# A vision tower on one core: GpSimd repacks each image's patches ahead of the patch embedding

## The chip, the cores and the metric

The kernel runs on one core of one Trainium2 chip. The metric is the device time of one execution in microseconds. The program is written by hand for five engines, each with its own queue of instructions: TensorE (PE; its weight loads are listed as PEld), VectorE (DVE), ScalarE (ACT), GpSimd (POOL) and SyncE (SP), which starts most of the transfers. The engines wait for each other by semaphores only.

## The reference

`x` holds 64 images of 3 x 176 x 208 in f32. Each is cut into 11 x 13 = 143 patches of 16 x 16 x 3 = 768 values, and each patch is multiplied by a 768 x 128 weight, so that one image gives 143 tokens of 128 values. Two class tokens come in front: 145 tokens an image. Four residual layers follow, cut to their cores here:

```python
h = cat(cls_tok, cat(cls_token, patches @ W.T + b) + pos_emb)
h = h + inner_step_attention(layernorm(h))   # 8 heads of 16, one gradient step on W_e, b_e per image
h = h + silu(sum over 64 maps of table cos/sin(h / (1 + |W|) + B) @ proj)
h = h + layernorm(x + causal_softmax_attention(x))          # x = layernorm(h)
h = h + moe(x), x = layernorm(h)      # attention of 8 heads, layernorm, gate, one of 8 experts a token
```

All is computed in f32.

## The kernel before, in words

The 64 images are worked in 16 chunks of 4 (`IMGS`), 580 tokens each. The stages of three or four neighbouring chunks are interleaved by hand: every engine has a function `body(i)` with 32 ticks, and at each tick it does its part of the back end of chunk i-1 (causal attention and the attention of the expert layer), of the routing of chunk i-2, of the front end of chunk i+1 (inner-step attention) and of the cosine and sine maps of chunk i. After the ticks comes the end of the back end, with its softmax. `body(-1)` to `body(2)` are written out, a loop runs over the middle, and the last ones are written out again without the parts that have nothing left to do. The order in which an engine meets the calls in `body` is the order of its queue, and a wait holds everything behind it on that engine. After the chunks, a last stage runs 44 tiles of 256 tokens through the experts.

**Patches in.** SyncE's `load(m, c)` (L387) brings image m of chunk c into `patches`, which has 96 partitions and two buffers, one for even and one for odd m: partition (q, channel, row in patch) holds 11 image rows of 208 values, shifted by q columns. It is six transfers. The buffer is free when the embedding that read it is done, so `load` waits for `emb{m+2}` of the chunk before (m < 2) or `emb{m-2}` of the same one.

**The embedding.** TensorE's `embed(m, c)` (L1275) waits for the six transfers and runs 8 products, one for each even column k of a patch, that add up in PSUM (`fr`). The weight is `patch_w[:, k]` (96 x 128), the moving operand is

```python
patches[:, m % 2, :, 2 * k:IW - 1:PS]
```

that is 11 x 13 = 143 columns, of which neighbours in a row lie 16 floats apart. In the trace each f32 product is two records, so an embedding is 16 records of line L1281.

**Where the embeddings stand.** Images 0, 1 and 2 of chunk i+2 fill gaps in TensorE's `back_end` of `body(i)`: image 0 after the second scores of the softmax, image 1 after the transposes of its output (L1510) while VectorE normalizes it, image 2 after the transposes of the normalized output (L1266) while ScalarE evicts them (L1064, L1065), ahead of the output product L1519. Image 3 of chunk i+1 stands at tick 1 of `body(i)`, ahead of the transposes of x3. VectorE's `embed_out` at tick 2 adds bias and position.

**VectorE and GpSimd around it.** After L1519, VectorE adds the residual (`y4_stats`), normalizes chunk i's x3 (five L704, `norm_out`) and finishes `t` (five L875, `t_out`); then its loop turns. GpSimd computes the reciprocal deviations of every layer norm with two short operations, `ln` (L501, L504), and some additions: at tick 0 `hb3` (L535), at tick 5 ln1, at tick 8 `hb` (L513), at tick 9 five indirect stores of routed rows (L553), at 11 and 13 lny and ln4, at 14 L544 and ln2; after the ticks `h2` (L529), ln3, `hold` (the copy L524) and ln5. VectorE's normalizations L704 wait for L504.

Of the kernel before, what the change touches and what calls it, by code (L numbers as in the profile page):

```python
# [34 lines left out]
PS = 16  # L35
# [4 lines left out]
IMGS = 4  # L40
# [32 lines left out]

TICKS = 2 * NI
STEP_TICKS = (1, 4, 8, 9, 12, 13, 17, 18, 21, 23, 25, 27)
EMB_PE = tuple(f"emb{m}" for m in range(IMGS))
EMB_DVE = ("cls", "emb01", "emb23")
FRONT_PE = ("h0", "x1T", "zg0", "zg1", "cross", "pT", "qT", "attn", "x2T")
# [47 lines left out]
def vit_tower(nc, x, cls_tok, tok_W, tok_b, tok_cls, tok_pos, W_phi, b_phi, W_e, b_e, W_g, g_bias, W_psi, b_psi,  # L126
# [3 lines left out]
    with ExitStack() as ctx:  # L130
# [48 lines left out]


        patches = sb("patches", [2 * C * PS, 2, PW, IW])
        h0T = sb("h0T", [D, IMGS, N])
        h0_tok = sb("h0_tok", [TT, NT, D])
        hb_tok = h0_tok
# [124 lines left out]
        su_pe = sem("setup_pe")  # L309
        su_act = sem("setup_act")  # L310
        x_loaded = [sem(f"{p}_images_loaded") for p in ("even", "odd")]
        e_pe, e_dve = sem("embed_pe"), sem("embed_dve")
        f_pe, f_act, f_dve, f_pool = sem("front_pe"), sem("front_act"), sem("front_dve"), sem("front_pool")
        t_pe, t_act, t_dve, t_pool = sem("trig_pe"), sem("trig_act"), sem("trig_dve"), sem("trig_pool")
        b_pe, b_act, b_dve, b_pool = sem("back_pe"), sem("back_act"), sem("back_dve"), sem("back_pool")
# [69 lines left out]
        @block.sync  # L385
        def _(sp):
            def load(m, c):  # L387

                if m < 2:
                    need(sp, e_pe, EMB_PE, f"emb{m + 2}", c - 1)  # L390
                else:
                    need(sp, e_pe, EMB_PE, f"emb{m - 2}", c)
                for q in range(2):
                    for ch in range(C):
                        at = C * PS * q + PS * ch
                        sp.dma_start(patches[at:at + PS, m % 2, :, 0:IW - q],
                                     x[IMGS * c + m, ch, :, q:IW].rearrange("(w r) k -> r w k", r=PS)
                                     ).then_inc(x_loaded[m % 2], 16)

            def body(i):  # L400

                for m in range(IMGS):
                    load(m, i + 2)

            with nc.allow_non_contiguous_dma(reason="bias columns, once"):
                for dst, src in first_loads:
                    sp.dma_start(dst, src).then_inc(loaded_e, 16)
            load(0, 0)
            load(1, 0)
            with nc.allow_non_contiguous_dma(reason="bias columns, once"):  # L410
                for dst, src in loads:
                    sp.dma_start(dst, src).then_inc(loaded_w, 16)
            sp.wait_ge(su_dve, ZEROED)
            for dst, src in padded:
                sp.dma_start(dst, src).then_inc(loaded_w, 16)
            load(2, 0)
            load(3, 0)
            for m in range(IMGS):
                load(m, 1)

            with nc.allow_non_contiguous_dma(reason="16 bytes a partition, once"):
                sp.dma_start(b1_cols.rearrange("e p k -> p e k"), b1c[:, :, :]).then_inc(scratch_set, 16)
            sp.wait_ge(su_dve, SU_DVE)
            for a in range(2):
                sp.dma_start(expert_rows[E * REGION + 128 * a:E * REGION + 128 * a + 128],
                             pad_rows[:, :]).then_inc(scratch_set, 16)
            body(0)
            body(1)
            with sp.Fori(2, CHUNKS - 2) as i:
                body(i)  # L430

            def load_tile(k, b, first):

                if not first:
                    sp.wait_ge(tile_mm, k - TB + 1)
                    take_waits(sp, sp_waited)
                    sp.wait_ge(tile_done, k - TB + 1)
                    take_waits(sp, sp_waited)
                sp.wait_ge(tile_at, k + 1)
                take_waits(sp, sp_waited)  # L440
                start = sp.value_load(where_i[0:1, b, 0:1], min_val=0, max_val=E * REGION)
                e = sp.value_load(where_i[0:1, b, 1:2], min_val=0, max_val=E - 1)
                loaded = tile_loaded[b]
                sp.dma_start(tail_w[b][:, 0:FF], W1[bass.ds(e, 1)].rearrange("e d f -> d (e f)")).then_inc(loaded, 16)
                sp.dma_start(tail_w[b][:, FF:].rearrange("p (k d) -> p k d", k=FC),
                             W2[bass.ds(e, 1)].rearrange("e (k p) d -> p (e k) d", p=128)).then_inc(loaded, 16)
                sp.dma_start(tail_b1[b], b1_cols[bass.ds(e, 1)].rearrange("e p k -> p (e k)")).then_inc(loaded, 16)
                sp.dma_start(tail_b2[b], b2[bass.ds(e, 1)].to_broadcast([128, D])).then_inc(loaded, 16)
                if first:
                    sp.wait_ge(routed, 80 * CHUNKS + 16 * 2 * E)  # L450
                sp.dma_start(tail_rows[b], expert_rows[bass.ds(start, MT)].rearrange("(a p) c -> p a c", a=2)
                             ).then_inc(loaded, 16)

            sp.wait_ge(scratch_set, 48)
            for b in range(TB):
                load_tile(b, b, True)
            with sp.Fori(1, TILES // TB) as i:
                for b in range(TB):
                    load_tile(TB * i + b, b, False)
            for b in range(TB):  # L460
                sp.wait_ge(stored[b], 32 * (TILES // TB))

        @block.gpsimd
        def _(pool):
# [42 lines left out]
            def front(tick, c):  # L507
# [8 lines left out]
                if tick == 14:  # L516
                    ln(f_dve, FRONT_DVE, "2", EPS, c, f_pool, FRONT_POOL)

            def hold(c):

                need(pool, f_dve, FRONT_DVE, "ln2", c)
# [26 lines left out]
            def route(tick, c):  # L548
                if tick == 9:
                    need(pool, r_dve, ROUTE_DVE, "run", c)  # L550
                    take_waits(pool, pool_waited)
                    for t in range(NT):
                        nc.gpsimd.indirect_dma_start(  # L553
                            out=expert_rows, out_offset=bass.IndirectOffsetOnAxis(ap=row_index[:, t:t + 1], axis=0),
                            in_=rows[:, t], in_offset=None).then_inc(routed, 16)

            pool.wait_ge(loaded_w, LOADED)
            pool.wait_ge(su_dve, SU_DVE)

            def body(i, fronts=True, trigs=True, backs=True, routes=True):  # L560
                for tick in range(TICKS):
                    if routes:
                        route(tick, i - 2)
                    if backs:
# [5 lines left out]
                    ln(n_dve, NORM_DVE, "3", EPS, i, n_pool, NORM_POOL)  # L570
                if fronts:
                    hold(i + 1)
                if backs:
                    ln(r_dve, ROUTE_DVE, "5", EPS, i - 1, r_pool, ROUTE_POOL)

# [1 line left out]
            body(0, backs=False, routes=False)  # L577
            body(1, routes=False)
            body(2)
            with pool.Fori(3, CHUNKS - 1) as i:  # L580
                body(i)
            body(CHUNKS - 1, fronts=False)
            body(CHUNKS, fronts=False, trigs=False)
            body(CHUNKS + 1, fronts=False, trigs=False, backs=False)


            pool.wait_ge(padded_at, 1)
            for a in range(2):
# [640 lines left out]
        def _(pe):  # L1229
# [45 lines left out]
            def embed(m, c):  # L1275

                if m == 0:
                    need(pe, f_act, FRONT_ACT, "x2Tb", c - 1)
                pe.wait_ge(x_loaded[m % 2], 96 * (2 * c + m // 2 + 1))
                for k in range(PS // 2):  # L1280
                    i = mm(fr[:, m // 2, NPATCH * (m % 2):NPATCH * (m % 2) + NPATCH], patch_w[:, k],  # L1281
                           patches[:, m % 2, :, 2 * k:IW - 1:PS], start=(k == 0), stop=(k == PS // 2 - 1))
                i.then_inc(e_pe, 1)

            def front(tick, c):
# [350 lines left out]
```

## Time and profile before

Three runs took 3063.1 to 3066.4 us, median 3065.7. The profiled execution took 3060.95 us, of which the span from the first to the last instruction is 3059.2.

| what | value |
|---|---|
| span, profiled execution's time | 3059.2 us, 3060.95 us |
| TensorE matmul busy | 2235.1 us (73%) |
| TensorE weight loads | 1478.9 us (48%), beside matmuls |
| VectorE busy | 2028.9 us (66%) |
| ScalarE busy | 1675.9 us (55%) |
| GpSimd busy | 573.6 us (19%), 499 instructions |
| chain that ended last | PE 40%, DVE 21%, issue 13%, ACT 11%, POOL 5%, DMA 5% |
| its line L1281 (embedding) | 6% |
| embedding matmul records, L1281 | 1024 of 426 ns, 265.0 us |
| patch loads, L396 | 384 transfers, 143 KB, 4.4 to 6.0 us to landing |
| VectorE, softmax end: L843, L845 | 0.41 us, 0.82 us |
| ScalarE, eviction of it: L1064, L1065 | 0.56 us, 0.26 us |
| granted TensorE clock, mean | 0.796 |

A row of the timeline gives start and duration in us, engine, line, operation and tiles, how many instructions were merged (x), and in brackets the idle time of the engine before it with what ended it. "issue" is time in which the engine waited for nothing that the profile shows. A granted clock of 1.00 is 2.4 GHz, of 0.50 is 1.2 GHz. Durations of pipelined matmuls overlap, so what counts for a burst is the distance from its start to the next burst's start.

### The profile page before, as it was taken

How to read it: one execution, taken by the hardware profiler on the slowest of the kernel's cores; microseconds unless marked ns; L12 is line 12 of the kernel's file. 1: busy time of each engine (PE TensorE's matmuls, PEld its weight loads, DVE VectorE, ACT ScalarE, POOL GpSimd, SP SyncE). 2: the span in 40 equal slices, each digit the busy share in tenths (PEclk: the TensorE clock that was granted, in tenths of full speed). 3: DMA queues.
4: the chain of work that ended last, by engine and by line, in shares of the span. 5: the costliest groups of instructions: out<-in, count | busy, mean ns of one | idle time of the engine just before them, and what ended most of it. 6: DMA issues, size and time to landing. Idle time of an engine off the chain costs nothing.

```text
span 3059.2 us, 56400 instructions
## 1 busy us (share of the span) xinstructions
PE 2235.1 (73%) x20869; PEld 1478.9 (48%) x20869; DVE 2028.9 (66%) x4750; ACT 1675.9 (55%) x1520; POOL 573.6 (19%) x499
## 2 busy tenths in 40 slices
PE   3678787877787878777777878787878767454776
PEld 3435454545454535454545444454545344334665
DVE  2487787776858585858585868686777865332443
ACT  0276566665656575656574747565666656111332
POOL 0011030302121111212121212030303020103333
PEclk6687887878888787979787878787878868657998
DMA  7412030303030303030303021111301000005564
GB/s 96 51 16 32 13 43 13 43 13 44 13 44 5 45 8 47 9 48 9 48 9 47 9 36 21 27 30 15 42 13 21 1 9 1 8 4 155 156 167 110
DMA packets 159188, 116.34 MB, mean 38 GB/s; under 512 B 39703, under 2 KB 149207, under 8 KB 158928
## 3 DMA queue, kind: packets, MB, share of 16 engines
q1 hardware_dynamic: 143760, 95.97, 20.1%
q0 software_dynamic: 15104, 16.57, 2.0%
q8 instruction: 180, 2.95, 0.5%
q14 instruction: 80, 0.66, 0.1%
q10 hardware_dynamic: 64, 0.20, 0.0%
HBM read 95.64 MB, written 17.74 MB: 37 GB/s over the span
## 4 chain that ended last, share of the span: by engine, by line
PE 40%; DVE 21%; issue 13%; ACT 11%; POOL 5%; DMA 5%; SPq 4%; DVEq 0%; ACTq 0%; POOLq 0%
PE psum L1346 7%; ACT trig_buf L1102 6%; PE psum L1281 6%; DVE kbuf L763 5%; PE psum L1455 5%; PE psum L1469 4%; DVE m L830 3%; POOL rstd L504 3%; DMA trig_buf<-expert_rows 3%; ACT trig_buf L1169 3%; PE psum L1301 2%; PE psum L1570 2%; DVE kbuf L771 2%; PE psum L1266 2%; DVE bn L691 2%
## 5 line engine op out<-in xcount | busy, mean ns | idle before, releaser
L1102 ACT ACTIVATE trig_buf<-kbuf 128x2320 f32<-128x2320 int16 x512 | 1067.7, 2135 | 140.8 <-PE psum L1346 109.1
L1346 PE MATMUL psum<-trig_buf,trig_w 128*32 128x290 f32 x8192 | 689.0, 464 | 140.3 <-ACT trig_buf L1102 94.0
L763 DVE TENSOR_SCALAR kbuf<-x2T,lut_s,lut_b 128x580 int16<-128x580 f32 x1024 | 553.6, 602 | 51.6 <-issue 44.7
L1346 PEld LDWEIGHTS psum<-trig_buf,trig_w 128*32 128x32 f32 x8192 | 236.1, 119 | 445.7 <-ACT trig_buf L1102 189.8
L773 DVE TENSOR_SCALAR kbuf<-kbuf 128x4640 int16<-128x4640 int16 x256 | 350.7, 1370 | 8.8
L1281 PE MATMUL psum<-patches,patch_w 96*128 96x143 f32 x1024 | 265.0, 426 | 50.5 <-DMA patches<-in_x_dram 39.9
L1281 PEld LDWEIGHTS psum<-patches,patch_w 96*128 96x128 f32 x1024 | 229.9, 264 | 83.8 <-DMA patches<-in_x_dram 45.0
L501 POOL TENSOR_SCALAR ve<-mv 116x5 f32<-116x5 f32 x80 | 29.7, 372 | 1166.6 <-DVE mv L696 1166.6
L1169 ACT ACTIVATE trig_buf<-psum 73x1160 f32<-73x1160 f32 (+1 forms) x128 | 145.1, 1134 | 188.4 <-PE psum L1455 188.2
L830 DVE TENSOR_REDUCE m<-psum 73x8 f32<-73x1160 f32 (+1 forms) x128 | 173.7, 1357 | 93.9 <-PE psum L1437 93.9
L1455 PE MATMUL psum<-qk_room 32*73 32x145 f32 (+1 forms) x2048 | 151.9, 439 | 112.5 <-ACT trig_buf L1169 110.0
L771 DVE TENSOR_SCALAR kbuf<-kbuf 128x2320 int16<-128x2320 int16 x256 | 205.4, 802 | 4.1
L1219 ACT ACTIVATE attn_room<-psum,trig_buf 128x256 f32<-128x256 f32 x176 | 78.3, 474 | 222.3 <-PE psum L1579 222.3
L553 POOL DMA_INDIRECT expert_rows<-rows,row_index x80 | 142.3, 1779 | 226.1 <-DVE run L921 188.9
L1455 PEld LDWEIGHTS psum<-qk_room 32*73 32x73 f32 (+1 forms) x2048 | 98.3, 215 | 164.3 <-ACT trig_buf L1169 128.8
L843 DVE RECIPROCAL r<-psum 116x40 f32<-116x40 f32 x16 | 6.5, 408 | 241.1 <-PE psum L1510 241.1
L529 POOL TENSOR_TENSOR h_tok<-h_hold,h_tok 116x640 f32<-116x640 f32 x16 | 27.4, 1712 | 736.5 <-ACT h_tok L1110 736.5
L1469 PE MATMUL psum<-trig_buf,v 73*32 73x145 f32 (+1 forms) x2048 | 138.3, 448 | 20.9 <-ACT trig_buf L1169 20.9
L1064 ACT ACTIVATE xT<-psum 128x464 f32<-128x464 f32 x32 | 17.9, 559 | 246.3 <-PE psum L1266 246.3
L504 POOL TENSOR_TENSOR rstd<-ve,minus_half 116x5 f32<-116x5 f32 x80 | 134.6, 1683 | 6.7
L1442 PE MATMUL psum<-ident,m 73*128 73x73 f32 (+1 forms) x128 | 36.9, 288 | 128.9 <-DVE m L830 128.1
L599 POOL DMA_INDIRECT out_dram<-attn_room,tail_ids x88 | 86.6, 984 | 189.2 <-DVE attn_room L1029 175.3
(281 smaller groups left out, 3459.6 us busy)
## 6 DMA issues: line engine op xcount, KB each, us to landing
patches<-in_x_dram SPq DMA_DIRECT2D x192, 143.0 KB, 4.4
patches<-in_x_dram SPq DMA_DIRECT2D x192, 142.3 KB, 6.0
trig_buf<-in_L_ffn_W_dram SPq DMA_DIRECT2D x88, 256.0 KB, 3.3
trig_buf<-expert_rows SPq DMA_DIRECT2D x44, 258.0 KB, 3.8
trig_buf<-in_L_ffn_b_dram SPq DMA_DIRECT2D x44, 64.0 KB, 3.5
out_dram<-attn_room,tail_ids POOLq DMA_INDIRECT x88, 3.9
expert_rows<-rows,row_index POOLq DMA_INDIRECT x80, 4.4
trig_buf<-b_cols SPq DMA_DIRECT2D x44, 2.0 KB, 3.3
```

What stands on the lines that cost most here:

```text
L504: nc.gpsimd.tensor_tensor(rstd[name][:, :], ve[name][:, :], minus_half[:, :], ALU.pow).then_inc(sem_out, 1)
L553: nc.gpsimd.indirect_dma_start(out=expert_rows, out_offset=bass.IndirectOffsetOnAxis(ap=row_index[:, t:t + 1], axis=0), in_=rows[:, t], in ...
L763: i = v.tensor_scalar(kbuf[:, b, 1, j], x2T[:, :], lut_s[:, n:n + 1], lut_b[:, n:n + 1], ALU.mult, ALU.add)
L771: v.tensor_scalar(kbuf[:, b, 0], kbuf[:, b, 1], float(LUT // 4), None, ALU.add).then_inc(t_dve, 1)
L773: v.tensor_scalar(kbuf[:, b], kbuf[:, b], LUT - 1, None, ALU.bitwise_and).then_inc(t_dve, 1)
L830: v.tensor_reduce(m4[0:n, r % 2, :].rearrange("p (j e) -> p j e", j=NJ)[:, :, HD:HD + 2], bk[0:n, :, 0:2 * N].rearrange("p j (g k) -> p j ...
L1102: a.activation(trig_buf[:, g % 2, cs], kbuf[:, g % KB, cs], ACT.Sin, bias=MINUS_PI, scale=FROM_LUT).then_inc(t_act, 1)
L1169: a.activation(p4[i % 2][0:n, t].rearrange("p j g k -> p j (g k)"), bk[0:n, :, 0:2 * N], ACT.Exp, scale=float(HD) ** -0.5).then_inc(b_act, 1)
L1281: i = mm(fr[:, m // 2, NPATCH * (m % 2):NPATCH * (m % 2) + NPATCH], patch_w[:, k], patches[:, m % 2, :, 2 * k:IW - 1:PS], start=(k == 0), ...
L1346: i = mm(acc_ps[32 * j:32 * j + 32, half, 0:HALF], trig_w[:, at:at + 32], trig_buf[:, g % 2, cs, j, HALF * half:HALF * half + HALF], start ...
L1455: k = mm(bk[0:n, j, N * g:N * g + N], k4T[rows_j, g, at + k0:at + k0 + n], q4T[rows_j, g, at:at + N], start=True, stop=True)
L1469: last = mm(acc_ps[32 * j:32 * j + 32, i % 2, N * g:N * g + N], v4[0:n, t, i, NJ * g + j], p4[i % 2][0:n, t, j, g], start=(t == 0), stop=( ...
```

## The change

A second buffer `packed` is added, of the same two halves: for each of the 8 even columns k it holds the 143 values of a partition side by side. GpSimd gets a function `pack(m, c)`: it waits for the image's transfers and for the embedding that last read this half of `packed`, and copies 96 partitions x 8 x 11 x 13 = 1144 values, read with a step of 16 floats and written in order. `embed` waits for the copy and reads `packed[:, m % 2, k]`; `load` waits for the copy that empties its buffer, and no longer for the embedding. In GpSimd's `body(i)`, image 3 of chunk i+1 is packed at the start of tick 0, images 0 and 1 of chunk i+2 at ticks 4 and 7 (after ln1 and ahead of `hb`), image 2 after `hold` and ahead of ln5; images 0 to 2 of the first chunk ahead of all bodies. GpSimd's loop now ends one chunk earlier, with one more body written out. The area in SBUF that GpSimd's own transfers use for their descriptors is set to 8192 bytes a partition; no size was given before, and the default is 16384.

```diff
+PACK_POOL = tuple(f"pack{m}" for m in range(IMGS))
...
+        packed = sb("packed", [2 * C * PS, 2, PS // 2, NPATCH])
...
             def load(m, c):
                 if m < 2:
-                    need(sp, e_pe, EMB_PE, f"emb{m + 2}", c - 1)
+                    need(sp, p_pool, PACK_POOL, f"pack{m + 2}", c - 1)
                 else:
-                    need(sp, e_pe, EMB_PE, f"emb{m - 2}", c)
+                    need(sp, p_pool, PACK_POOL, f"pack{m - 2}", c)
...
+            def pack(m, c):
+
+                pool.wait_ge(x_loaded[m % 2], 96 * (2 * c + m // 2 + 1))
+                take_waits(pool, pool_waited)
+                if m < 2:
+                    need(pool, e_pe, EMB_PE, f"emb{m + 2}", c - 1)
+                else:
+                    need(pool, e_pe, EMB_PE, f"emb{m - 2}", c)
+                take_waits(pool, pool_waited)
+                nc.gpsimd.tensor_copy(packed[:, m % 2].rearrange("p k (w h) -> p k w h", w=PW),
+                                      patches[:, m % 2].rearrange("p w (h k t) -> p k w h t", k=PS // 2, t=2)[:, :, :, :, 0]
+                                      ).then_inc(p_pool, 1)
...
+            for m in range(3):
+                pack(m, 0)
             pool.wait_ge(loaded_w, LOADED)
             pool.wait_ge(su_dve, SU_DVE)
...
                 for tick in range(TICKS):
+                    if tick == 0 and fronts:
+                        pack(3, i + 1)
+                    for m in range(2):
+                        if embeds and tick == 4 + 3 * m:
+                            pack(m, i + 2)
                     if routes:
                         route(tick, i - 2)
...
                 if fronts:
                     hold(i + 1)
+                if embeds:
+                    pack(2, i + 2)
                 if backs:
                     ln(r_dve, ROUTE_DVE, "5", EPS, i - 1, r_pool, ROUTE_POOL)
...
-                pe.wait_ge(x_loaded[m % 2], 96 * (2 * c + m // 2 + 1))
+                need(pe, p_pool, PACK_POOL, f"pack{m}", c)
                 for k in range(PS // 2):
                     i = mm(fr[:, m // 2, NPATCH * (m % 2):NPATCH * (m % 2) + NPATCH], patch_w[:, k],
-                           patches[:, m % 2, :, 2 * k:IW - 1:PS], start=(k == 0), stop=(k == PS // 2 - 1))
+                           packed[:, m % 2, k], start=(k == 0), stop=(k == PS // 2 - 1))
...
-    nc = _bacc.Bacc("TRN2", target_bir_lowering=False, num_devices=1)
+    nc = _bacc.Bacc("TRN2", target_bir_lowering=False, num_devices=1, dynamic_dma_scratch_size=8192)
```

## Rows read from the trace of the kernel before

**Rows 1.** The chain in order of time, 1140 to 1350 us: start, duration, work

```profile
1174.17 3.88 PE psum L1281 x16
...
1190.06 4.17 PE psum L1281 x16
...
1212.73 1.12 DVE x_room L704 x4
...
1308.14 4.16 PE psum L1281 x16
```

**Rows 2.** Timeline of TensorE, one chunk: start, duration, line, tiles, count, [idle before]

```profile
1178.38 4.06 PE L1281 MATMUL psum<-patches,patch_w 96*128 96x143 f32 x16
...
1182.26 1.27 PE L1519 MATMUL psum<-wo,qk_room 128*116 128x128 f32 x10
...
1188.18 1.88 PE L1346 MATMUL psum<-trig_buf,trig_w 128*32 128x290 f32 x16 [4.65 <-issue]
...
1237.89 1.26 PE L1323 MATMUL psum<-pT,wnew 128*128 128x145 f32 x8 [0.91 <-ACT pT L1081]
...
1239.08 1.19 PE L1346 MATMUL psum<-trig_buf,trig_w 128*32 128x290 f32 x16
...
1332.36 2.38 PE L1510 MATMUL psum<-ident,attn_room 128*116 128x128 f32 x10 [0.53 <-ACT attn_room L1160]
...
1334.54 4.08 PE L1281 MATMUL psum<-patches,patch_w 96*128 96x143 f32 x16
```

**Rows 3.** Short windows of TensorE: stretch, length, busy (records), granted clock, DMA, GB/s

```profile
1174.00:1176.00 2.00, 2.00 (x10) 0.78 0.00 0
...
1190.00:1192.00 2.00, 2.00 (x12) 0.51 1.15 122
...
1308.00:1312.00 4.00, 4.00 (x20) 0.50 0.00 0
```

**Rows 4.** Timeline of GpSimd, steady chunks

```profile
1186.70 1.21 POOL L504 TENSOR_TENSOR rstd<-ve,minus_half 116x5 f32<-116x5 f32 x1
...
1209.53 0.51 POOL L501 TENSOR_SCALAR ve<-mv 116x5 f32<-116x5 f32 x1 [17.92 <-DVE mv L696]
...
1248.10 2.11 POOL L544 TENSOR_TENSOR x_tok<-x_tok,bo_row 116x640 f32<-116x640 f32 x1 [2.77 <-PE psum L1266]
...
1304.55 1.53 POOL L529 TENSOR_TENSOR h_tok<-h_hold,h_tok 116x640 f32<-116x640 f32 x1 [47.03 <-ACT h_tok L1110]
...
1398.10 1.28 POOL L553 DMA_INDIRECT expert_rows<-rows,row_index  x1 [4.04 <-issue]
```

**Rows 5.** Timeline of VectorE, the same chunk

```profile
1187.53 1.36 DVE L704 TENSOR_SCALAR x_tok<-h_tok,mv,rstd 116x128 f32<-116x128 f32 x5
...
1194.99 2.06 DVE L763 TENSOR_SCALAR kbuf<-x2T,lut_s,lut_b 128x580 int16<-128x580 f32 x4 [4.78 <-issue]
...
1200.30 0.46 DVE L780 TENSOR_TENSOR s<-psum,maskA 73x292 f32<-73x292 f32 x1 [0.38 <-PE psum L1375]
...
1212.47 1.37 DVE L704 TENSOR_SCALAR x_room<-h_tok,mv,rstd 116x128 f32<-116x128 f32 x5 [0.50 <-POOL rstd L504]
...
1248.72 3.28 DVE L763 TENSOR_SCALAR kbuf<-x2T,lut_s,lut_b 128x580 int16<-128x580 f32 x4
...
1334.78 0.41 DVE L843 RECIPROCAL r<-psum 116x40 f32<-116x40 f32 x1 [13.98 <-PE psum L1510]
```

**Rows 6.** Timeline of all engines at the second chunk's embedding

```profile
110.07 0.72 POOL L524 COPY h_hold<-h_tok 116x640 f32<-116x640 f32 x1
...
110.22 1.67 DVE L704 TENSOR_SCALAR x_room<-h_tok,mv,rstd 116x128 f32<-116x128 f32 x5 [1.77 <-POOL rstd L504]
...
132.60 0.17 DVE L711 COPY h0T<-addend 128x8 f32<-128x8 f32 x1
...
144.21 0.77 PE L1272 MATMUL psum<-ident,h0T 128*116 128x128 f32 x5
```

**Rows 7.** The chain that ended last, first 260 us

```profile
124.41 11.21 DMA patches<-in_x_dram
```

More of the change, by code:

```diff
@@ L311, in vit_tower @@
         x_loaded = [sem(f"{p}_images_loaded") for p in ("even", "odd")]
-        e_pe, e_dve = sem("embed_pe"), sem("embed_dve")
+        e_pe, e_dve, p_pool = sem("embed_pe"), sem("embed_dve"), sem("patches_packed")
         f_pe, f_act, f_dve, f_pool = sem("front_pe"), sem("front_act"), sem("front_dve"), sem("front_pool")
@@ L555, in route, with body @@
                             in_=rows[:, t], in_offset=None).then_inc(routed, 16)
+            for m in range(3):
+                pack(m, 0)
             pool.wait_ge(loaded_w, LOADED)
             pool.wait_ge(su_dve, SU_DVE)
-            def body(i, fronts=True, trigs=True, backs=True, routes=True):
+            def body(i, embeds=True, fronts=True, trigs=True, backs=True, routes=True):
                 for tick in range(TICKS):
+                    if tick == 0 and fronts:
[3 more added lines that the diff above has]
+                            pack(m, i + 2)
                     if routes:
@@ L579, in _ @@
             body(2)
-            with pool.Fori(3, CHUNKS - 1) as i:
+            with pool.Fori(3, CHUNKS - 2) as i:
                 body(i)
-            body(CHUNKS - 1, fronts=False)
-            body(CHUNKS, fronts=False, trigs=False)
-            body(CHUNKS + 1, fronts=False, trigs=False, backs=False)
+            body(CHUNKS - 2, embeds=False)
+            body(CHUNKS - 1, embeds=False, fronts=False)
+            body(CHUNKS, embeds=False, fronts=False, trigs=False)
+            body(CHUNKS + 1, embeds=False, fronts=False, trigs=False, backs=False)
             pool.wait_ge(padded_at, 1)
```

## The prediction

> **What bounds the kernel now.** I read the page first: no engine is busy all the time, and its chain (part 4) changes engine every few microseconds. So this is a chain of dependences, and a busy share says little. Then the chain in order of time for one steady chunk, 1188.18 to 1348.34 us, about 160 us, repeated for the 13 chunk steps in which all four embeddings run. The reader should look for the embedding line, L1281, in it [rows 1]: the embedding of image 0 (1308.14), of image 1 (1174.17) and of image 3 (1190.06) are on the chain as entries of 3.9 to 4.2 us. Image 2 stands at 1178.38 in TensorE's own timeline [rows 2], between the transposes of `on` and the output product L1519, with no gap behind it: VectorE's residual add waits for L1519, so image 2 is on a path of the same length. Third, the timelines of GpSimd and VectorE, side by side, where the new copies land.
>
> **What an adjoining operand is worth.** An embedding is 8 products, 16 records in the trace. Image 2, at full clock, goes from 1178.38 to 1182.26: 3.88/16 = 0.2425 us a record of 143 columns [rows 2]. A product with an equally large weight (128x128) and 145 adjoining columns, L1323, takes (1239.08 - 1237.89)/8 = 0.149 us [rows 2], so 0.147 for 143. Gain at full clock: 16 x (0.2425 - 0.147) = 1.5 us.
>
> At half clock there is nearly nothing to win. Image 0 runs wholly at 0.50 [rows 3] and takes 4.16/16 = 0.26 us a record [rows 1]; adjoining columns at that clock, L1510, take (1334.54 - 1332.36)/10 = 0.218 for 128 [rows 2], that is 0.244 for 143. Bounds 0 to 0.26 us for the whole image; I take 0. Image 1 starts in the half clock, which rises inside 1174 to 1176 (mean 0.78, so 0.88 us of these two are still at half) [rows 3]. Its first 0.92 us stay, with 3.5 records; the other 12.5 take 0.147. That is 2.75 instead of 3.91: 1.15 us. Behind both images the next inputs are ready in time (VectorE's `on` needs 1.2 us, ScalarE's `onT` 0.8, by the table of the profile). So L1519 ends 2.7 us earlier in each of 13 chunk steps: **-35 us**. TensorE and VectorE both pause for some 4.7 us at the loop's turn [rows 2, 5]; both pauses begin when the work of the step ends, so they move along.
>
> **How long one repacking takes.** The trace has no GpSimd copy with a stride. Lower bound: the adjoining copy L524, 0.72 us for 640 elements [rows 6], so 1.29 us for 1144. Upper bound: the two-operand addition L544, 2.11 us for 640 while VectorE disturbs it [rows 4], so 3.8 us. Nearest: the same operand with the same 64-byte step as TensorE reads it, 0.2425 us for 143 columns, that is 1.70 ns an element; 1144 of them are 1.95 us, and with a tenth more for starting I take **2.15 us**. Since this is the uncertain number, call it D.
>
> The trace bears on a rule here, so it is weighed: the Trainium skill, page "GPSIMD Engine Reference", section "Performance pitfalls for Q7 kernels", says that a read with a byte step over 8 costs about 2.9 cycles an element instead of about 1.9. At the 1.2 GHz of the same page that is an estimate of 2.76 us, and the sum below would be +25 instead of +7. No row here shows a strided GpSimd read.
>
> **Where the copies land.** GpSimd and VectorE disturb each other. L544 starts at 1248.10 and ends at 1250.21; VectorE's four L763 at 1248.72 take 3.28 us instead of 2.06 [rows 4, 5]. At 110.07 the copy L524 (0.72) runs while the normalization L704 starts at 110.22: 1.67 instead of the 1.36 of other L704 [rows 5, 6]. So a copy that starts as GpSimd gets free for it holds L704 back by its length less 0.41 us: D - 0.41 = 1.74.
> - pack1 (tick 7) is queued right behind the two operations of ln1. VectorE's L704 at 1212.47 has waited for just these [0.50 <-POOL rstd, rows 5], and it is on the chain at 1212.73 [rows 1]. The image is there: its load starts after pack3, some 24 us before. So x1 comes 1.74 us late in steps 0 to 13: 14 x 1.74 = **+24 us**. Behind pack1 in GpSimd's queue stands only `hb`, which is wanted at tick 14.
> - pack3 (tick 0) is queued behind ln5, whose second operation ends at 1187.91 [rows 4]. VectorE is in the middle of five L704 (1187.53, 1.36 us) and then makes `t` [rows 5]. Either the copy comes between, and x3, `t` and the loop's turn come 1.74 late, or it waits until VectorE is through, and embedding 3 (now at 1190.06) starts about as late. In the first case VectorE's own slack of 0.38 us at L780 [rows 5] covers a part: 1.36. Steps 1 to 14: 14 x 1.36 = **+19 us**. The gain of embedding 3 itself is behind VectorE and counts nothing.
> - pack0 follows `hb3` and falls into VectorE's pause (4.78 us before L763, rows 5); ln1, next in the queue, runs at 1209.53 after 17.92 us of waiting for VectorE [rows 4]. pack2 stands before ln5, beside the index work of VectorE, after which VectorE idles 13.98 us [rows 5]. Both are hidden; were the cover gone, each would cost up to 1.7 us a step, 23 us.
>
> **Loads and SP.** Images 2 and 3 of a chunk are now loaded after pack0 and pack1, thus far earlier; 0 and 1 are asked for at about the old time or earlier. In a steady chunk no embedding waits for a load, so nothing is won. At the start it is: the second chunk's image 3 waits 11.21 us for its data [rows 7]. Without that, VectorE is next late: it is free at 132.60 [rows 6], 3.5 later by two copies, and the token transposes, at 144.21 now [rows 6], can start at about 137: -7; at the third chunk I take -1.5 by the same reasoning. Against it, in the first chunk images 2 and 3 are waited for and then packed on the path: 2D = +4.3. Together **-4 us**.
>
> **The halved descriptor area.** Ahead of one indirect store of rows, the 35th, GpSimd waits 4.04 us for nothing that the profile shows [rows 4], and again ahead of the 70th. If that is the room for descriptors coming round, half the room makes it two times more. Bounds: 0 (another cause, or hidden) and 2 x 4 = 8; I take **+3**, as GpSimd is some 2 us ahead of VectorE there.
>
> **Sum**: -35 + 24 + 19 - 4 + 3 = **+7 us** on the profiled execution's 3060.95 (span 3059.2 and 1.75 around it). The median of the runs shown is 4.75 above that execution: 3065.7 + 7 = 3072.7, **3073 us**. With D the sum moves by 30 us per microsecond (14 + 14 + 2): no change at D = 1.9.
>
> **Rivals.**
> 1. *The strided copy costs as two operands do.* L529, undisturbed, takes 1.53 us for 640 with two reads an element [rows 4]: D = 2.74, 0.59 more, +18 on the sum: +25, 3091 us. For it: the step of 64 bytes already makes TensorE's read slower. Against: it is one operand. The skill's rule named above ends here.
> 2. *The copy runs at the speed of an adjoining one* (the other side). D = 1.29 gives 7 - 30 x 0.86 = -19: 3047 us. It decides from D below 1.9; place: pack1 against L704. For it: L524. Against: TensorE's slower read of the same data, 0.2425 against 0.147.
> 3. *VectorE gets through.* If L704 is not held back (1.67 against 1.36 is one case), pack1 and pack3 fall off the chain: 7 - 43 = -36, 3030 us. Against: L763 at 1248.72.
> 4. *Pack3 late enough to keep TensorE's clock low.* From 1190 to 1192 the clock is at 0.51, just after the pause at the loop's turn [rows 3]; if TensorE then waits for pack3 and works at half clock for 3 us more: 14 x 2.5 = +35 on the sum, 3108 us.
> 5. *The change does not quicken the products* (the 0.2425 has another cause, such as the 96 partitions): 7 + 35 = 3108 us.
>
> **Chances.** Forecast (D from 1.8 to 2.45, sum -4 to +16) 0.36, of which slower 0.20, same 0.14, faster 0.02. Rival 1: 0.22. Rival 2: 0.20. Rival 3: 0.12. Rival 4: 0.07. Rival 5: 0.03. A measurement of this kernel tells no change from one of about 0.2% (6 us). Slower: 0.20 + 0.22 + 0.07 + 0.03 = 0.52; same 0.14; faster 0.02 + 0.20 + 0.12 = 0.34. The range takes in rivals 1 to 3 and stops short of the last two: 3028 to 3102. The likeliest case's own range is 3062 to 3082.
>
> **What would show it.** Records of L1281 near 0.147 us apart at full clock and still near 0.25 for image 0. The copy's own mean duration, which decides between the forecast and rivals 1 and 2. L704 of x1 lengthened from 1.36 to about 3.1 with pack1 beside it (rival 3: unchanged). The pause of VectorE at the loop's turn starting later relative to L1519. The forecast is wrong if D is under 1.6 or over 2.5, if pack1 or pack3 find VectorE idle, or if the clock falls in stretches where it is now full.

## The result, and the profile after

The changed kernel took 3052.6 us (median of 15 runs, 3041.3 to 3064.8) against 3071.1 us (15 runs of the kernel before beside it): ratio 0.995, 95% interval 0.9934 to 0.9967. That is faster by 0.5%, by this ratio some 15 us, where 7 us slower was forecast. The profiled execution has a span of 3041.1 us, 18.1 less than before.

The page's groups after, for the new copy and for the embedding (line, tiles, count, then busy time and mean ns of one, and the idle time before it):

```profile
L530 POOL COPY packed<-patches 96x1144 f32<-96x1144 f32 x64 | 144.5, 2259 | 92.0 <-DMA patches<-in_x_dram 47.5
...
L1305 PE MATMUL psum<-packed,patch_w 96*128 96x143 f32 x1024 | 209.4, 380 | 90.0 <-POOL packed L530 82.8
```

The copy takes 2.26 us in the mean. The median is 2.15, the value taken for D. A product record takes 380 ns instead of 426.

TensorE at the turn that [rows 2] shows before (L1305 embeds, L1543 is the output product, L1370 the old L1346):

```profile
1171.34 2.14 PE L1305 MATMUL psum<-packed,patch_w 96*128 96x143 f32 x16
1173.32 1.25 PE L1543 MATMUL psum<-wo,qk_room 128*116 128x128 f32 x10
1176.17 1.19 PE L1370 MATMUL psum<-trig_buf,trig_w 128*32 128x290 f32 x16 [1.60 <-ACT trig_buf L1126]
1181.07 4.18 PE L1305 MATMUL psum<-packed,patch_w 96*128 96x143 f32 x16 [3.71 <-POOL packed L530]
```

Embedding 2 fills 1.98 us up to the output product (3.88 before). The pause of 4.65 us behind the output product [rows 2] has shrunk: TensorE goes on after 1.60 us (1.6 to 2.2 in ten turns). The row names ScalarE, but ScalarE is done 1.1 us behind the product in every turn; experiment 3 shows what the rest goes with. Embedding 3 then waits 3.71 us for its copy.

VectorE at the same turn, which paused 4.78 us [rows 5]; L787 is the old L763:

```profile
1178.57 3.30 DVE L728 TENSOR_SCALAR x_tok<-h_tok,mv,rstd 116x128 f32<-116x128 f32 x5
1181.79 1.39 DVE L899 SCALAR_TENSOR_TENSOR rows<-y_tok,rstd,b_row 116x128 f32<-116x128 f32 x5
1183.11 5.12 DVE L787 TENSOR_SCALAR kbuf<-x2T,lut_s,lut_b 128x580 int16<-128x580 f32 x4
...
1204.79 3.15 DVE L728 TENSOR_SCALAR x_room<-h_tok,mv,rstd 116x128 f32<-116x128 f32 x5 [0.50 <-POOL rstd L506]
```

No pause stands in front of L787. Three operations are longer instead: x3's normalization 3.30 (1.36 in [rows 5]), L787 5.12 (2.06), x1's normalization 3.15 (1.36). GpSimd shows what lay beside them:

```profile
1178.87 2.15 POOL L530 COPY packed<-patches 96x1144 f32<-96x1144 f32 x1
1181.95 2.62 POOL L550 TENSOR_TENSOR h_tok<-h_tok,beta_row 116x640 f32<-116x640 f32 x1 [0.94 <-DVE x_tok L728]
1184.53 2.39 POOL L530 COPY packed<-patches 96x1144 f32<-96x1144 f32 x1
...
1204.72 2.10 POOL L530 COPY packed<-patches 96x1144 f32<-96x1144 f32 x1
```

These are pack3, `hb3`, pack0 and pack1. The 2.15 us of pack3 cost x3 1.94 us, the 2.10 us of pack1 cost x1 1.79.

Times of the two kernels behind the end of the output product, mean of the ten turns of the loop, worked out from the timelines:

| what starts | before | after | difference |
|---|---|---|---|
| embedding 3 | 6.15 | 6.50 | +0.35 |
| transposes of x3 | 10.20 | 10.47 | +0.27 |
| ln1 on GpSimd | 25.94 | 26.79 | +0.85 |
| transposes of x1 | 30.30 | 32.91 | +2.61 |
| indirect stores | 42.04 | 44.06 | +2.02 |
| embedding 0 | 124.34 | 126.46 | +2.12 |
| transposes L1510 (L1534) | 148.63 | 149.92 | +1.29 |
| end of the next output product | 160.42 | 158.70 | -1.72 |

So the front end is not earlier in spite of the shorter pause, x1 loses 1.77 at pack1, and embeddings 1 and 2 gain 3.0. Ten turns give 17 of the 18 us; the rest cancels.

### The profile page after: what moved, and what is told of

Its sections match the earlier page's. It is cut to its first block, busy times and chain, and to the rows that moved or that the text cites. A ratio compares the mean times of both kernels' runs of the same rounds, so it can differ in the third digit from the quotient of the medians.

```text
span 3041.1 us, 56661 instructions
## 1 busy us (share of the span) xinstructions
PE 2165.4 (71%) x20869; PEld 1434.5 (47%) x20869; DVE 2152.6 (71%) x4750; ACT 1676.3 (55%) x1520; POOL 718.5 (24%) x563
## 4 chain that ended last, share of the span: by engine, by line
PE 36%; DVE 23%; issue 13%; ACT 11%; POOL 7%; DMA 4%; SPq 3%; DVEq 0%; POOLq 0%; ACTq 0%
DVE kbuf L787 6%; ACT trig_buf L1126 6%; PE psum L1305 6%; PE psum L1370 5%; PE psum L1479 5%; PE psum L1493 4%; POOL rstd L506 3%; DVE m L854 3%; DMA trig_buf<-expert_rows 3%; ACT trig_buf L1193 3%; DVE bn L715 2%; PE psum L1594 2%; DVE kbuf L795 2%; PE psum L1290 2%; DVE x_room L728 2%
## 5 line engine op out<-in xcount | busy, mean ns | idle before, releaser
L1370 PE MATMUL psum<-trig_buf,trig_w 128*32 128x290 f32 x8192 | 689.5, 464 | 133.7 <-ACT trig_buf L1126 127.4
L787 DVE TENSOR_SCALAR kbuf<-x2T,lut_s,lut_b 128x580 int16<-128x580 f32 x1024 | 618.9, 666 | 6.9 <-ACT x2T L1089 6.9
L1370 PEld LDWEIGHTS psum<-trig_buf,trig_w 128*32 128x32 f32 x8192 | 237.7, 120 | 445.1 <-ACT trig_buf L1126 229.4
L1305 PE MATMUL psum<-packed,patch_w 96*128 96x143 f32 x1024 | 209.4, 380 | 90.0 <-POOL packed L530 82.8
L1305 PEld LDWEIGHTS psum<-packed,patch_w 96*128 96x128 f32 x1024 | 196.8, 273 | 104.5 <-POOL packed L530 84.5
L530 POOL COPY packed<-patches 96x1144 f32<-96x1144 f32 x64 | 144.5, 2259 | 92.0 <-DMA patches<-in_x_dram 47.5
```

The costliest lines, as they stand in the source:

```text
L530: nc.gpsimd.tensor_copy(packed[:, m % 2].rearrange("p k (w h) -> p k w h", w=PW), patches[:, m % 2].rearrange("p w (h k t) -> p k w h t", ...
L787: i = v.tensor_scalar(kbuf[:, b, 1, j], x2T[:, :], lut_s[:, n:n + 1], lut_b[:, n:n + 1], ALU.mult, ALU.add)
L1370: i = mm(acc_ps[32 * j:32 * j + 32, half, 0:HALF], trig_w[:, at:at + 32], trig_buf[:, g % 2, cs, j, HALF * half:HALF * half + HALF], start ...
```

## The experiments

**Theory.** At its loop's turn, the jump back to the loop's first instruction, an engine needs instruction packets, which the transfers' view lists as a kind of their own ("instruction", queues q8 and q14). Before, images 3 and 0 are asked for after embeddings 1 and 2, just ahead of the turn, and these packets stand behind them on the same DMA engines: that is the pause. Since the change frees a buffer at the copy, no image flies there. **Rival.** The pauses belong to the place of the code in the loops and have nothing to do with loads.

The share of the DMA engines says when images fly. Windows of the kernel before (the last three columns: TensorE's granted clock; DMA share, the time that the packets took as a share of 16 engines' time, over 1 where packets overlap; GB/s):

```profile
1183.50:1185.50 2.00, 0.04 (x1) 0.00 (x0) 1.81 (x6) 1.27 (x1) 0.00 (x0) 1.00 1.19 132
```

and after, from the end of the output product on, and 8 us later, when image 1 flies, asked for at the end of pack3:

```profile
1174.60:1176.60 2.00, 0.43 (x8) 0.30 (x12) 1.87 (x6) 2.00 (x2) 0.00 (x0) 1.00 0.03 8
...
1182.60:1184.60 2.00, 2.00 (x11) 2.00 (x10) 2.00 (x4) 0.00 (x0) 2.00 (x2) 0.50 1.14 171
```

**1. The loads put back.**

```diff
                     need(sp, p_pool, PACK_POOL, f"pack{m - 2}", c)
+                if m in (0, 3):
+                    take_waits(sp, sp_waited)
+                    need(sp, e_pe, EMB_PE, "emb1" if m else "emb2", c if m else c - 1)
```

> The changed kernel, with the images of even and odd parity asked for as late as before: image 3 also waits for embedding 1 of its own chunk, image 0 of the next chunk also waits for embedding 2. Copies, their places and the adjoining reads stay. Theory (the queue at the turn): the pauses of TensorE and VectorE at the loop's jump back are the engines' own instruction packets, which stand behind the image packets on the same DMA engines. It expects TensorE's pause after the output product to be over 4 us again in the ten loop turns (1.2 to 2.2 in the changed kernel), VectorE's over 3 us (0 there), and the time up by about 10 x 2.2 = 22 us (2.2 is how much later the x3 statistics come in turns with the pause than in the written-out bodies of the kernel before): ratio to the kernel before 1.000 to 1.005 instead of 0.995. Rival (the place of the code): the pauses hang on how the loops of the engines are laid out and how many instructions they hold, not on the loads; pauses stay gone and the ratio stays 0.995.

Measured: 3094.8 us, ratio 1.0073 (1.0051 to 1.0094), 38 us above the change. TensorE's pauses are 3.2 to 4.5 us, VectorE's 5.9 to 6.9, in all ten turns; in two of them, of 3.2 us, ScalarE ends only just before TensorE goes on. The ratio lies above the 1.000 to 1.005 expected. One turn of it, TensorE and then VectorE:

```profile
1044.15 1.73 PE L1373 MATMUL psum<-trig_buf,trig_w 128*32 128x290 f32 x16 [4.45 <-issue]
1049.09 4.18 PE L1308 MATMUL psum<-packed,patch_w 96*128 96x143 f32 x16 [3.21 <-POOL packed L533]
...
1053.23 2.53 DVE L790 TENSOR_SCALAR kbuf<-x2T,lut_s,lut_b 128x580 int16<-128x580 f32 x1 [6.86 <-issue]
```

The rival falls here. But image 3 is late too (its copy starts 7 us behind the output product, 4.3 in the change), so the 38 us are not the pauses' alone.

**2. One image put back.** Image 0 alone waits for embedding 2 (the line of experiment 1 for m = 0).

> The changed kernel with one load moved: image 0 of the next chunk is asked for only after embedding 2, as in the kernel before, so that it flies across the end of the output product; image 3 stays as early as the change made it, and so do the copies. This is the change as the prediction thought it, pauses included. If the pauses' vanishing is what the prediction missed: TensorE's pause back to 3 us or more, VectorE's x3 statistics 1 to 2 us later a turn than in the changed kernel, time 10 to 25 us above it, ratio to the kernel before 0.998 to 1.003. Rival (the late image 3 and not the pauses made loads_in_turn slow): ratio as the changed kernel, 0.994 to 0.996.

Measured: 0.9943 (0.9922 to 0.9965), as the change. TensorE's pause is 1.9 to 2.3 us, of which ScalarE's work takes the first 1.1; VectorE's is 0 to 0.75 us:

```profile
1028.34 1.19 PE L1373 MATMUL psum<-trig_buf,trig_w 128*32 128x290 f32 x16 [1.98 <-ACT trig_buf L1129]
```

The expectation missed, and the windows say where: the product ends at 1026.4, and the image flies only from there.

```profile
1024.40:1026.40 2.00, 1.96 (x18) 1.76 (x16) 0.00 (x0) 1.99 (x2) 0.00 (x0) 1.00 0.03 9
1026.40:1028.40 2.00, 0.06 (x4) 0.07 (x8) 1.88 (x6) 2.00 (x2) 0.00 (x0) 1.00 0.84 184
```

In experiment 1 the DMA share is 1.15 in the 2 us ahead of that point. Here TensorE's packet, the q8 packet of experiment 3, begins 0.9 to 1.2 us ahead of the end of the product and has landed 0.3 us behind it at the latest, so an image that starts there comes too late to hold it. Whether the late image 3 or the pauses weigh more in experiment 1 this run doesn't tell; the next pair does without copies.

**3. No copies, loads away from the turn, and back.** The half descriptor area leaves room for a third patch buffer; images 0 and 2 share one, 1 and 3 have one each.

```diff
-        patches = sb("patches", [2 * C * PS, 2, PW, IW])
+        patches = sb("patches", [2 * C * PS, 3, PW, IW])
...
+                if m == 2:
+                    need(sp, e_pe, EMB_PE, "emb0", c)
+                else:
+                    need(sp, f_pe, FRONT_PE, "h0", c - 1)
```

`h0` is the step of the token transposes. In third_turn image 1 waits for `emb1`, 0 for `emb2` and 3 for `emb3` of the chunk before instead.

> The kernel before with half the descriptor area, and a third patch buffer in the room that this frees (exactly 9152 bytes a partition): images 0 and 2 share one, 1 and 3 have one each, and images 0, 1 and 3 of the next chunk are asked for only once the token transposes of the chunk are made, well behind the loop's turn. No copies; the products read with the 64-byte step. Theory (the queue at the turn): both pauses are gone in the ten loop turns, embedding 3 starts about 3.5 us after the output product instead of 6.1, and the time falls by about 10 x 2.2 = 22 us against the kernel before with half the area: ratio to the kernel before about 0.994 to 0.996. Rival (the place of the code): pauses as before, ratio that of the half area alone, 1.002.

> third_room with its loads back at the turn: image 1 is asked for after embedding 1, image 0 after embedding 2 (both fly across the output product), image 3 of the next chunk after embedding 3. Image 3 of this chunk is there a chunk ahead, as in third_room. Theory (the queue at the turn): TensorE's pause over 3.5 us and VectorE's over 3 us again in the ten loop turns, ratio 0.988 to 0.998. Rival (third_room's gain was image 3 being early, and the pauses hang on the place of the code): ratio 0.977 to 0.981, pauses about 1 us.

> The kernel before with half the descriptor area and nothing else. If the 4 us waits ahead of an indirect store (35th and 70th) are the room coming round, there are four of them, at stores about 17 apart, and each new one costs 2 to 3.6 us: +4 to +7 us, ratio 1.0015 to 1.0025. If they have another cause there are two of them and the time is unchanged.

Measured: third_room 3006.8 us, 0.9786 (0.9758 to 0.9813); with its loads back at the turn 0.9977 (0.9959 to 0.9995); the half area alone 0.9997 (0.9979 to 1.0015). One turn of third_room:

```profile
1164.47 1.19 PE L1347 MATMUL psum<-trig_buf,trig_w 128*32 128x290 f32 x16 [1.02 <-issue]
...
1170.89 2.44 DVE L764 TENSOR_SCALAR kbuf<-x2T,lut_s,lut_b 128x580 int16<-128x580 f32 x4 [0.77 <-issue]
```

and of third_turn:

```profile
1184.23 2.16 PE L1347 MATMUL psum<-trig_buf,trig_w 128*32 128x290 f32 x16 [3.71 <-issue]
...
1191.65 2.06 DVE L764 TENSOR_SCALAR kbuf<-x2T,lut_s,lut_b 128x580 int16<-128x580 f32 x4 [4.46 <-issue]
```

These two differ in nothing but when images are asked for, and image 3 is early in both: 0.0191, 59 us, are the images at the turn (49 us between the two profiled executions, 4.8 of them in each of the ten turns). The rival gave them the same time, so it falls here too. I had expected 22 for both pauses, from VectorE's x3 statistics in written-out bodies; that measure was too small, since in those bodies embedding 3 is late for its image too (it starts 3.4 to 3.7 us behind the product, 1.05 in third_room).

The packets themselves, in the kernel before from 1191.5 to 1193.5, ahead of VectorE's start at 1194.99:

```profile
q1 hardware_dynamic: 120, 0.09, 38.1%
q8 instruction: 1, 0.02, 5.4%
q14 instruction: 1, 0.01, 3.0%
```

Each packet has a start and a duration in the trace. In the turn shown [rows 2] q8's packet begins 0.65 us behind the end of the product and takes 1.74 us; in third_room's turn above it begins 2.16 us ahead of that end and takes 1.31. TensorE goes on 2.25 and 1.88 us after its end. q14's packet begins at +8.79 and at +5.51 and takes 0.95 and 0.46 us, and VectorE goes on 1.71 and 1.48 us after its end. No packet carries an engine's name, but the distance says whose it is: in all 140 loop turns of the fourteen traces of this case TensorE goes on 1.8 to 2.3 us after the end of q8's packet, also where the row names ScalarE, and all 105 pauses of VectorE at a turn that are over 0.3 us end 1.4 to 2.1 us after the end of q14's. So the pauses follow these packets, and images in flight make the packets late. That a packet stands behind image packets on one DMA engine is not shown, as the traces don't name a packet's engine.

**4. The products alone.** The kernel before, and third_room, with an adjoining slice of the patch rows as the moving operand. Nothing is repacked, so both leave out the right pixels: their tokens are not the reference's, and only their time counts.

```diff
-                           patches[:, m % 2, :, 2 * k:IW - 1:PS], start=(k == 0), stop=(k == PS // 2 - 1))
+                           patches[:, m % 2, :, 13 * k:13 * k + 13], start=(k == 0), stop=(k == PS // 2 - 1))
```

> The kernel before, in which the embedding products read 13 adjoining elements of each patch row instead of 13 elements 64 bytes apart; nothing is repacked, so other pixels enter. Loads as before. The prediction's term: embeddings 1 and 2 shorten by 1.15 and 1.5 us on the path, 13 x 2.7 = 35 us, ratio 0.9886; the pauses at the turn stay and move along. Where embedding 0 and 3 gain too (13 x 0.8 more) 0.985. Rival (the products are not quickened, or VectorE is late anyway): 0.998 to 1.0.

> third_room whose products read 13 adjoining elements of each patch row (nothing is repacked, so other pixels enter): both gains without a copy. If the four copies at the end of the step cost nothing in end_held, this is no faster: 0.958 to 0.964. If those copies still cost 1 us a step, it is 0.955 or less.

Measured: 0.9829 (0.9792 to 0.9866) and 0.9604 (0.9577 to 0.9630). In the profiled execution of the first, L1281 to the end of the output product gains 2.8 us a step, the span 32 us; the runs say 52, with 41 as the near end of their interval, where 35 was expected. The second lies in the range expected for copies that cost nothing. VectorE's pauses in products_only grow to 5.5 to 6.8 us, with the images asked for closer to the turn: the DMA share is 0.3 to 0.4 from 3 to 2 us ahead of the product's end, and 1.2 in the kernel before.

**5. All copies where VectorE waits.** pack1, pack3 and the next chunk's pack0 go from ticks 7, 0 and 4 to the end of GpSimd's step, beside pack2 and ahead of ln5. In end_held the load of image 1 also waits for the token transposes.

```diff
                 if embeds:
+                    pack(1, i + 2)
                     pack(2, i + 2)
+                    pack(3, i + 2)
+                if after:
+                    pack(0, i + 3)
...
+                if m == 1:
+                    take_waits(sp, sp_waited)
+                    need(sp, f_pe, FRONT_PE, "h0", c - 1)
```

> The changed kernel with all four copies at the end of GpSimd's step, in front of ln5, where VectorE waits for ScalarE and TensorE: pack1, pack2, pack3 of the next chunk and pack0 of the one behind it. No load is held back, so images 1 and 2 are asked for as pack3 and pack0 end, just ahead of the output product, and fly across the loop's turn. Theory (the queue at the turn): both pauses are back (TensorE over 3 us, VectorE over 4 us), while no copy stands beside VectorE's normalizations: near the kernel with adjoining reads and no copies, ratio 0.980 to 0.988. Rival (the pauses belong to the place of the code, or the gain came from the copies being issued early): no pauses, ratio 0.965 to 0.975.

> As end_natural, and image 1 of the next chunk (with image 2 behind it in SP's queue) is asked for only once the token transposes of this chunk are made, some 20 us behind the output product. Theory (the queue at the turn): no image flies at the turn, TensorE's pause is 1 us or less and VectorE's under 1.1 us as with the third patch buffer, embedding 3 starts within 2 us of the output product; both gains stand together: third_room's 0.979 less the products' 0.017, ratio 0.960 to 0.970, some 2950 to 2980 us. Rival: the same time as end_natural.

Measured: 3011.7 us, 0.9774 (0.9734 to 0.9813), and 2964.9 us, 0.9612 (0.9565 to 0.9658). One turn of end_natural:

```profile
1002.28 1.19 PE L1371 MATMUL psum<-trig_buf,trig_w 128*32 128x290 f32 x16 [1.91 <-ACT trig_buf L1127]
...
1013.63 2.06 DVE L788 TENSOR_SCALAR kbuf<-x2T,lut_s,lut_b 128x580 int16<-128x580 f32 x4 [6.59 <-issue]
```

and of end_held:

```profile
1145.24 1.19 PE L1374 MATMUL psum<-trig_buf,trig_w 128*32 128x290 f32 x16 [1.87 <-ACT trig_buf L1130]
...
1150.79 2.46 DVE L791 TENSOR_SCALAR kbuf<-x2T,lut_s,lut_b 128x580 int16<-128x580 f32 x4 [0.75 <-issue]
```

In end_natural VectorE pauses for 5.5 to 7.4 us, and TensorE, with 1.9 to 2.3, hardly more than in end_held (1.6 to 2.2). Image 1 is asked for as pack3 ends, about with the output product, and image 2 behind it, so TensorE's packet is through and VectorE's is not; in the 2 us from 1009.4 it comes amid image packets whose time exceeds that of the engines:

```profile
q1 hardware_dynamic: 344, 0.26, 114.5%
q14 instruction: 1, 0.01, 3.1%
```

The expectation of a TensorE pause missed; it had the images "just ahead" of the product. The ratio lies between the ranges of theory and rival. In end_held the ratio is as expected, but TensorE's pause is over the 1 us expected, and embedding 3 starts 2.7 to 3.6 us behind the product, not within 2. The one held load is worth 0.016, some 50 us. end_held beats both kernels of the case, by 118 us and, by the ratios, 104, and by the ratios equals third_products, which has no copy: in that place the copies cost nothing that these runs can tell (0.0008, each interval some 0.003 to 0.005 to a side). The two profiled executions are 43 us apart, all the same. 26 of these are five turns of third_products in which the work between embedding 0 and L1534 takes 19.1 us instead of 24.2, with the granted clock at 1.00 in part of it; end_held has no such turn. Whether that is chance or the copies' doing these runs don't show.

**6. The copies back, one by one.** From end_held, pack0 goes to tick 4 (`if embeds and tick == 4: pack(0, i + 2)`); then pack3 to tick 0; then, without the held load, pack1 to tick 7, which is the change. pack1_end is the change with pack1 at the end.

> end_held with one copy put back where the change has it: pack0 at tick 4, behind the addition of beta, beside VectorE's first products of the phase step. In end_held these take 2.46 us behind a pause of 0.75 us, in the changed kernel 5.12 us without one. If pack0's lengthening of them is on the path: 5.12 - 3.21 = 1.9 us a step, 14 steps, 27 us, ratio to the kernel before 0.970 instead of 0.961. The prediction's step (pack0 is hidden): 0.961. Where it is hidden, the whole distance from end_held to pack1_end (0.961 to 0.9895) is pack3's.

> pack1_end with image 1 (and image 2 behind it) asked for only after the token transposes, as in end_held. Against pack0_tick4 it differs by pack3 standing at tick 0, behind ln5, instead of at the end of the step. In pack1_end no pause is left, so holding the load should change nothing: ratio 0.987 to 0.992. pack3's part is then this ratio less that of pack0_tick4; by VectorE's x3 alone (3.30 us instead of 1.36) it is 14 x 1.94 = 27 us, 0.009; if TensorE's late embedding 3 and its clock count too, 0.012 to 0.020.

> The changed kernel with one copy moved: pack1 stands no longer behind ln1 (tick 7) but behind the hold copy at the end of the step, in front of pack2. Theory (the prediction's step on pack1): the normalization of x1 is held 1.77 us by it in each of 14 steps; without it 14 x 1.77 = 25 us go, 3028 us, ratio to the kernel before 0.987 instead of 0.995. Rival (the lateness of x1 is swallowed further on, or another engine is late there): ratio 0.993 to 0.995.

Measured: 0.9694 (0.9668 to 0.9720), 0.9917 (0.9890 to 0.9943), 0.9895 (0.9868 to 0.9921). Embedding 3 and the transposes behind it in pack0_tick4, and a window from there (third figure from the end: the granted clock):

```profile
1153.78 2.23 PE L1308 MATMUL psum<-packed,patch_w 96*128 96x143 f32 x16
1155.95 0.72 PE L1293 MATMUL psum<-ident,x_tok 116*128 116x116 f32 x5
```

```profile
1156.50:1158.50 2.00, 2.00 (x21) 1.09 (x20) 1.27 (x4) 1.79 (x3) 2.00 (x1) 1.00 0.01 4
```

and of pack30_held:

```profile
1187.33 4.18 PE L1309 MATMUL psum<-packed,patch_w 96*128 96x143 f32 x16 [3.67 <-POOL packed L533]
1191.30 1.18 PE L1294 MATMUL psum<-ident,x_tok 116*128 116x116 f32 x5
```

```profile
1188.80:1190.80 2.00, 2.00 (x10) 2.00 (x9) 2.00 (x4) 0.00 (x0) 2.00 (x2) 0.50 0.02 4
```

TensorE waits 3.67 us for pack3, its granted clock is 0.50 when the copy has come (1.2 GHz instead of 2.4), embedding 3 takes 4.18 us instead of 2.23, and only behind it stand the transposes of x3. These start 10.47 us behind the output product instead of 5.68 (means of ten turns), ln1 at 26.90 instead of 22.20: 4.7 us a step, 14 steps, 66 us. The runs say 68, more than the 0.012 to 0.020 (37 to 61 us) expected; the two profiled executions are 61 us apart, although two turns of pack30_held are of the quick kind of experiment 5. x3 itself is not what these transposes wait for: in the change's rows above VectorE is done with it at 1181.87, and they start at 1185.04. pack0 makes VectorE's first products of the phase step (L763 before) longer by 1.9 us, as expected, of which the loop's period keeps 1.2 (153.8 us instead of 152.6). The runs say 25 us for it, uncertain by some 16; the two profiled executions differ by 2 us the other way.

pack1_end gives x1's normalization back (1.37 us, 3.15 in the change), and x1's transposes come 4.36 us after ln1 instead of 6.13. By the indirect stores 0.6 us of that is lost again, and the loop's period is 158.3 us instead of 158.7. By the runs pack1 costs between 10 us (against pack30_held) and 17 (against pack1_end), where 24 was forecast.

**The change as a ladder**, each rung from the ratios above, at 3070 us:

| step | ratio | us | forecast |
|---|---|---|---|
| adjoining products (products_only) | 0.9829 | -52 | -35 |
| images away from the turn, half area (third_products) | 0.9604 | -69 | 0; area +3 |
| four copies at the end (end_held) | 0.9612 | +2 | 0 |
| pack0 to tick 4 (pack0_tick4) | 0.9694 | +25 | 0 |
| pack3 to tick 0 (pack30_held) | 0.9917 | +68 | +19 |
| pack1 to tick 7 (the change) | 0.9950 | +10 | +24 |
| sum | | -15 | +11 |

Each ratio is to the kernel before as run beside it. A rung is uncertain by some 10 to 16 us. The start's -4 makes the forecast's +7 of the +11.

## Why the prediction was wrong

The time lay in the range, on the other side of no change. That it lay so near is luck: a gain of 69 us that the sum put at nothing and some 74 us of cost above the forecast nearly cancel.

- **The step that failed: "both pauses begin when the work of the step ends, so they move along."** VectorE's pause went away and TensorE's shrank from 4.3 to 1.8 us in the mean; by the ladder that is 69 us, 59 where the images at the turn alone differ (experiment 3). The prediction took the pauses as part of the loop and asked only which copies they cover. Its part on loads looked for embeddings that wait for an image, found none in a steady chunk, and concluded that nothing is won; experiments 1 and 3 show that the images' waiters were the turns. The rows were there: [rows 3] shows a DMA share of 1.15 from 1190 to 1192, it is 1.19 in the window above, and the turns into written-out bodies have no such pause of TensorE.
- **pack3, +19, was sized at the wrong engine.** Its price was VectorE's (1.36; measured 1.94). "The gain of embedding 3 itself is behind VectorE and counts nothing" overlooked that the transposes of x3 stand behind embedding 3 in TensorE's queue. With the pauses out of the way that wait sets the end: 68 us. This is rival 4's mechanism, clock included, at 4.7 us a step instead of its 2.5.
- **pack0 was hidden under a pause that went.** The prediction named the price if the cover were gone, 23 us; it is 25 by the runs, uncertain by some 16.
- **Both errors nearly cancel.** The images' leaving the turn gave 69 us; pack3 and pack0 took 93, where 19 was forecast. In the table of the turn one sees that as the same place: transposes of x3 at 10.20 behind the pause, at 10.47 behind pack3.
- **pack1** holds x1 by 1.77 us as worked out (1.74). It doesn't stay a full loss: 0.6 us are back by the indirect stores. What gives them back I did not find.
- **The products.** Embeddings 1 and 2 gain 3.0 us a step (2.7). Embedding 0, counted nothing, is not quite nothing: between it and L1534 two of ten turns take 20.3 us instead of 24.2, with the granted clock at 1.00 for part of the scores. That is 8 us over ten turns. Of the 100 loop turns in kernels with the adjoining read 21 are quick by 1.3 to 5.2 us, of the 40 with the 64-byte read none; what decides which turns I did not find.
- **D** is 2.15 as taken. The Trainium skill, "GPSIMD Engine Reference", "Performance pitfalls for Q7 kernels", made 2.76 us an estimate for it; the trace's 2.15 us decide. Rivals 1 and 2 fall by the 2.15, rival 3 by L728's 3.15 and 3.30, and rival 5 by embedding 2's 1.98 us.
- **The start** came out with the other sign: the first transposes of x3 start at 245.1 instead of 240.1 us, 5 later where 4 earlier was forecast. Waits for images became waits for copies, 2.8 us longer together; the rest I did not follow. TensorE's embeddings up to 260 us, after:

```profile
  POOL packed L530: 35.6, 4
```

and before:

```profile
  DMA patches<-in_x_dram: 32.8, 5
```

- **The half area.** The 4 us waits of [rows 4], ahead of the 35th and the 69th store (not the 70th), are now at four stores, 17 apart, one of them

```profile
911.50 1.80 POOL L568 DMA_INDIRECT expert_rows<-rows,row_index  x1 [3.97 <-issue]
```

and in ring_before as well. So they are the area coming round, as assumed; but ring_before's time moves by no more than -6 to +5 us, so the +3 can't be told from nothing.

## What to carry to other kernels

A pause at a loop's turn put down to "issue" is not a fixed price: look at what the DMA engines move in the microseconds ahead of it, and ask for bulk data well behind the turn. When a stall goes, price every new wait again with its cover gone, on each engine that stands in a queue behind it, here TensorE as well as VectorE. Helper copies on GpSimd belong where VectorE waits for others: the four copies cost some 100 us with three of them at other ticks, and at the end of the step nothing that the runs can tell.

## What the runs showed of the hardware that I had not expected

- An engine's loop turn waits for an instruction packet, and image loads in flight make it late. With no image in flight the turn costs TensorE 0.6 to 1.2 us and VectorE 0.7 to 1.1 (third_room); in the change TensorE's 1.6 to 2.2 hold 1.1 of ScalarE's. With images in flight it is 3.2 to 5.2 and 3.0 to 7.4. The Trainium skill, "Runtime: NRT & Kernel Launch", "Instruction fetch mechanics", says that a taken branch out of the prefetched window has to fetch its target by DMA before execution goes on. The traces agree: TensorE goes on 1.8 to 2.3 us after the end of such a packet in all 140 turns.
- The two engines' packets come at different times. Images that fly from the end of the output product on hold VectorE alone, by 5.5 to 7.4 us where two follow each other (end_natural) and by at most 0.75 where one does (load0_in_turn); images that fly from 2 us ahead of it hold both (experiment 1).
- While GpSimd copies, VectorE's f32 normalization stands almost still: 2.15 us of copy made 1.36 us into 3.30, 2.10 made it 3.15.
